# xnT of the output projection: DMA transposes from ScalarE's queue in place of TensorE transposes and VectorE copies

## What was changed

ScalarE issues four transposing DMAs a tile from `xnb` straight to `xnT`, where TensorE transposed into PSUM and VectorE copied out. `xnb` gets four buffers, each with a semaphore. VectorE waits for finished transposes ahead of the sums over `xnT`, and TensorE and GpSimd ahead of the feed-forward stage.

```diff
@@ -133,14 +133,14 @@
 
 
     xnT = [at(0, 32).al("xnT0", [128, NKT, 1024], BF16), at(96, 32).al("xnT1", [128, NKT, 1024], BF16)]
-    RA, RB = at(155, 9), at(196, 9.5)
-    xnb1 = RA.al("xnb1", [128, 512], BF16)
+    RA, RB = at(153, 11), at(196, 9.5)
+    xnb_late = [RA.al(f"xnb{i}", [128, 512], BF16) for i in range(1, 4)]
     boB1 = RA.al("boB1", [128, 512], F32)
     xs2 = RA.al("xs2", [128, 512], F32)
     xs = [RA.al(f"xs{i}", [128, 512], F32) for i in range(2)] + [xs2]
     x_y = [RB.al(f"x_y{i}", [128, 512], F32) for i in range(3)]
     boB = [RB.al("boB0", [128, 512], F32), boB1]
-    xnb = [RB.al("xnb0", [128, 512], BF16), xnb1]
+    xnb = [RB.al("xnb0", [128, 512], BF16)] + xnb_late
     RD = at(164, 32)
     woB = [RD.al(f"woB{i}", [128, NKT, 512], BF16) for i in range(2)]
 
...
@@ -471,6 +471,8 @@
             e.dma_start(wdB[slot][:, s * SEG:(s + 1) * SEG, :],
                         wd4[j, :, s * SEG:(s + 1) * SEG, :]).then_inc(d_wd[slot][s], 16)
 
+        for b in range(4):
+            e.wait_ge(d_xt[b], 64 * 16)
         e.wait_ge(v_s, 64)
         for i in range(3):
             e.wait_ge(d_ss[i], 16 * (22 if i == 0 else 21))
@@ -652,10 +654,6 @@
         for j in range(4):
             for il in range(NT):
                 t = j * 16 + il
-                e.wait_ge(t_xt, t + 1)
-                e.tensor_copy(xnT[il // 8][:, 4 * j:4 * j + 4, (il % 8) * 128:(il % 8 + 1) * 128],
-                              psb[4 + t % 4][:, 0:512].rearrange("p (q t) -> p q t", q=4)
-                              ).then_inc(v_xt, 1)
                 e.wait_ge(g_xs, t + 1)
                 e.wait_ge(a_xb, t + 1)
                 if il == 0:
@@ -668,6 +666,9 @@
                         e.wait_ge(d_wo[(j + 1) % 2], 16 * ((j + 1) // 2 + 1))
                     scale_wo(j + 1, 2 * (il - 8))
                     scale_wo(j + 1, 2 * (il - 8) + 1)
+                if j == 3 and il == 8:
+                    for b in range(4):
+                        e.wait_ge(d_xt[b], 64 * 14)
                 if j == 3 and 8 <= il < 13:
                     sums_b(0, il - 8)
                 if t == 61:
@@ -819,10 +822,16 @@
                              ps[g % 3].rearrange("p (t c) -> p t c", t=4), AF.Identity,
                              bias=bqP[:, m:m + 1]).then_inc(a_q, 1)
         for t in range(64):
+            j, il = t // 16, t % 16
             e.wait_ge(g_xs, t + 1)
-            if t >= 2:
-                e.wait_ge(t_xt, t - 1)
-            e.activation(xnb[t % 2], xs[t % 3], AF.Copy).then_inc(a_xb, 1)
+            if t >= 4:
+                e.wait_ge(d_xt[t % 4], 64 * (t // 4))
+            e.activation(xnb[t % 4], xs[t % 3], AF.Copy).then_inc(a_xb, 1)
+            e.wait_ge(a_xb, t + 1)
+            for q in range(4):
+                e.dma_start(xnT[il // 8][:, 4 * j + q, (il % 8) * 128:(il % 8 + 1) * 128],
+                            xnb[t % 4][:, q * 128:(q + 1) * 128],
+                            transpose=True).then_inc(d_xt[t % 4], 16)
         for i, (m, p) in enumerate(PROBLEMS):
             e.wait_ge(t_m, 7 * i + 1)
             if i >= 1:
@@ -923,21 +932,10 @@
                 token_sum(2 * (m - 3))
                 token_sum(2 * (m - 3) + 1)
 
-        def transposes_xn(t):
-            e.wait_ge(a_xb, t + 1)
-            if t >= 4:
-                e.wait_ge(v_xt, t - 3)
-            for q in range(4):
-                ins = e.transpose(psb[4 + t % 4][:, q * 128:(q + 1) * 128],
-                                  xnb[t % 2][:, q * 128:(q + 1) * 128], idtb)
-            ins.then_inc(t_xt, 1)
-
         e.wait_ge(v_a, 1)
         for j in range(4):
             for il in range(NT):
                 t = j * 16 + il
-                if t > 0:
-                    transposes_xn(t)
                 if il == 0:
                     e.wait_ge(v_wo, j + 1)
                 if t == 0:
@@ -948,8 +946,6 @@
                     ins = e.matmul(ps[t % 4], qT[:, il, k, :],
                                    woB[j % 2][:, k, :], start=(k == 0), stop=(k == NKT - 1))
                 ins.then_inc(t_y, 1)
-                if t == 0:
-                    transposes_xn(0)
 
         def product(i, j, a, b):
             for k in range(8):
@@ -964,7 +960,8 @@
             b_11p22, b_11p12, b_21p22 = sumB[p][:, 0], sumB[p][:, 1], sumB[p][:, 2]
             e.wait_ge(v_wf, m + 1)
             if i == 0:
-                e.wait_ge(v_xt, 64)
+                for b in range(4):
+                    e.wait_ge(d_xt[b], 64 * 16)
                 e.wait_ge(v_s, 64)
             if i >= 2:
                 e.wait_ge(v_c22, i - 1)
```

More of the change, by code:

```diff
@@ L198, in build_program @@
     d_p = [sem("d_p0"), sem("d_p1")]
+    d_xt = [sem(f"d_xt{i}") for i in range(4)]
     d_as, d_aT = sem("d_as"), sem("d_aT")
@@ L219, in build_program @@
     t_q, a_q = sem("t_q"), sem("a_q")
-    v_wo, g_xs, a_xb, t_xt, v_xt, t_y, v_s = (sem("v_wo"), sem("g_xs"), sem("a_xb"), sem("t_xt"),
-                                             sem("v_xt"), sem("t_y"), sem("v_s"))
+    v_wo, g_xs, a_xb, t_y, v_s = (sem("v_wo"), sem("g_xs"), sem("a_xb"), sem("t_y"), sem("v_s"))
     v_b, v_wf, t_m, v_h = sem("v_b"), sem("v_wf"), sem("t_m"), sem("v_h")
```

## What the kernel has to compute

```python
def attn(X):                                  # called with X = xn
    QKV = layernorm(X) @ W_in + b_in
    Q, K, V = split(QKV, 3)
    K, V = rotary(K), rotary(V)
    A = 0.5 * sum(cos_sim(K) * cos_sim(V), over tokens) + 0.5
    return (A[:, None, :] * Q) @ W_out + b_out + X

def ffn(x):                                   # Wg, Wu, Wd = (wq - 128) * scale
    return (silu(x @ Wg.T) * (x @ Wu.T)) @ Wd.T

xn = layernorm(x)
s = attn(xn)
g = silu(ffn(xn))
out = x + s * g
```

## Baseline

| | |
|---|---|
| median of 3 runs | 2874.4 us (2872.18 to 2876.76) |
| profiled execution | 2875.79 us |
| its span, slowest core | 2874.2 us (all cores 2854.3 to 2874.2) |
| PE busy | 2668.0 us, 93% |
| DVE busy | 1255.4 us, 44% |
| ACT busy | 527.3 us, 18% |
| POOL busy | 540.0 us, 19% |
| mean granted TensorE clock, slowest core | 0.974 |
| DMA, whole span | 298.21 MB, mean 104 GB/s |
| output projection, from first to last of its stage | about 770 to 1036 us of the span |

### Profiler output for the unedited kernel

The page is one execution under the profiler, slowest core; times in us unless marked ns, Lnnn a source line. Parts: engine busy times, 40 slices in busy tenths (PEclk is TensorE's granted clock), DMA queues, the critical chain, the costliest instruction groups (busy, mean ns, idle before and its releaser), DMA issues.

```text
span 2874.2 us, 36357 instructions; the slowest of 8 cores (2854.3 to 2874.2 us)
## 1 busy us (share of the span) xinstructions
PE 2668.0 (93%) x12184; PEld 1205.9 (42%) x12432; DVE 1255.4 (44%) x1981; ACT 527.3 (18%) x1028; POOL 540.0 (19%) x517
## 2 busy tenths in 40 slices
PE   5999899989988989999999999999998899999999
PEld 2544344434444434434444444344343344444444
DVE  4832566101144485555555554555556123322322
ACT  3622232211211111211121111112111000000000
POOL 2410000000111223333333333333333100000000
PEclk9999999999999999999999999999999999999999
DMA  7841622444255432323323323324533977674762
GB/s 188 202 85 32 137 68 66 93 119 107 71 145 151 139 80 50 66 53 59 63 49 65 63 48 66 57 54 73 104 61 60 215 203 163 187 219 103 162 156 66
DMA packets 191082, 298.21 MB, mean 104 GB/s; under 512 B 105777, under 2 KB 118193, under 8 KB 182705
## 3 DMA queue, kind: packets, MB, share of 16 engines
q0 software_dynamic: 22032, 114.34, 23.4%
q1 hardware_dynamic: 168866, 181.53, 21.4%
HBM read 343.03 MB, written 67.12 MB: 143 GB/s over the span
## 4 chain that ended last, share of the span: by engine, by line
PE 81%; DVE 7%; DMA 7%; issue 3%; SPq 0%; POOL 0%; ACT 0%; DVEq 0%; ACTq 0%; POOLq 0%
PE ps L956 33%; PE ps L1003 19%; PE ps L919 7%; PE ps L887 7%; PE ps L877 7%; PE ps L948 6%; DVE wsB L645 4%; DMA hT<-h_scr 2%; DMA wvB<-wv 1%; DMA s_scr<-xs 1%; DVE wgB L638 1%; DMA rop<-rope 1%; DVE wuB L638 1%; DMA p_t<-p_scr 1%; PE ps L901 1%
## 5 line engine op out<-in xcount | busy, mean ns | idle before, releaser
L1003 PE MATMUL ps<-wdB,hT 128*128 128x512 bf16 x2759 | 608.7, 380 | 18.4 <-DMA hT<-h_scr 15.4
L956 PE MATMUL ps<-sumB,wsB 128*128 128x512 bf16 x2071 | 467.6, 379 | 2.2
L1003 PEld LDWEIGHTS ps<-wdB,hT 128*128 128x128 bf16 x2816 | 276.2, 98 | 350.7 <-issue 20.9
L956 PE MATMUL ps<-xnT,wsB 128*128 128x512 bf16 x1379 | 326.6, 388 | 1.7 <-issue 0.2
L956 PEld LDWEIGHTS ps<-sumB,wsB 128*128 128x128 bf16 x2112 | 206.7, 98 | 249.1
L956 PE MATMUL ps<-xnT,wuB 128*128 128x512 bf16 x691 | 198.6, 436 | 96.8 <-DVE wsB L645 91.1
L877 PE MATMUL ps<-wkB,xn2T 128*128 128x512 bf16 x1003 | 235.8, 385 | 21.8 <-DMA wkB<-wk 10.2
L887 PE MATMUL ps<-wvB,xn2T 128*128 128x512 bf16 x1000 | 233.2, 382 | 8.9 <-DMA wvB<-wv 7.5
L948 PE MATMUL ps<-woB,qT 128*128 128x512 bf16 x998 | 235.7, 388 | 4.0 <-DVE xnT L656 1.6
L919 PE MATMUL ps<-xn2T,wqB 128*128 128x512 bf16 x1002 | 222.4, 380 | 1.3 <-issue 0.2
L956 PEld LDWEIGHTS ps<-xnT,wsB 128*128 128x128 bf16 x1408 | 142.4, 101 | 181.5 <-issue 27.4
(11 more groups left out here) (91 smaller groups left out, 2192.3 us busy)
## 6 DMA issues: line engine op xcount, KB each, us to landing
wdB<-wd POOLq DMA_DIRECT2D x24, 1408.0 KB, 24.6
wgB<-wg POOLq DMA_DIRECT2D x44, 512.0 KB, 6.0
wuB<-wu POOLq DMA_DIRECT2D x44, 512.0 KB, 8.8
h_scr<-hst SPq DMA_DIRECT2D x176, 128.0 KB, 7.2
hT<-h_scr SPq DMA_DIRECT2D x16, 1408.0 KB, 9.1
x_t<-x SPq DMA_DIRECT2D x16, 1024.0 KB, 8.1
x_y<-x SPq DMA_DIRECT2D x64, 256.0 KB, 3.7
s_scr<-xs SPq DMA_DIRECT2D x64, 256.0 KB, 2.2
```

Source lines behind the costliest of these rows:

```text
L956: ins = e.matmul(bank(i, j), a[:, k, :], b[:, k, :], start=(k == 0), stop=(k == 7))
L1003: ins = e.matmul(ps[t % 8], hT[il][:, k, :], wdB[SLOT_OF[n]][:, k, :], start=(k == order[0] * SEG), stop=(k == order[3] * SEG + SEG - 1))
```

## Timing with the edit

Run time went up by 4.3%.

The changed kernel takes 2999.51 us (median of 4 runs, 2995.21 to 3002.67) against 2875.58 us before (4 runs, 2872.18 to 2877.41): a ratio of 1.0431, 95% interval 1.0413 to 1.0449, so slower by 124 us. Runs in which the cores of a die were held at a lower granted clock are left out of all comparisons here.

A forecast was written before the change was run, and what follows sets the result against it. TensorE bound the output projection before; transposes would pace it at 5.0 us a tile, losing 84 us, with the gain of at most 16 us becoming waiting time. Forecast 2950 us, no exact sum shown; range 2861 to 3090.

The forecast's parts named there:

- TensorE's gain becomes waiting time: Output projection: the time saved on TensorE by dropping its transposes turns into waiting, as the DMA transposes set the pace.
- the transposes slow the stores and loads: Output projection: transposing DMAs also slow the stores and loads that share the DMA engines; no size given.
- The reason for the pace: Output projection: 512 short rows cost a DMA queue 5.0 us, so the transposes pace the stage at 5.0 us a tile.
- The term of 84 us: Output projection: loss over 64 tiles paced by the transposes at 5.0 us instead of 3.68 us, 84 us.
- The gain of at most 16 us: Output projection: removed TensorE transposes save 13 us, VectorE copies over the last eight tiles 3 us; at best 2858 us.
- The other side of the forecast: Output projection: four issues cost about as much as plain ones, all fits under 3.45 us, ending at 2860 us; faster had 0.27.

## Looking back

### Why the prediction was right on the direction, and where its steps missed

**Main cause.** A DMA that transposes holds ScalarE's sequencer for 1.26 us, and no less when it moves half the data, and ScalarE issues four a tile behind its own copy: 0.63 + 5.0 us and the hand-overs make 5.85 us, where TensorE needs 3.45 us for a tile's 16 products. Over 64 tiles the output projection went from 271.2 to 398.0 us, 126.8 us where the whole span grew by 125.6 us, and the kernel from 2875.6 to 2999.5 us (1.0431, interval 1.0413 to 1.0449). With the same data in one transpose of 128 x 512 a tile the kernel took 2843.7 us; in eight of 64 x 128, 3322 us. The time follows the number of transposing instructions. Why one holds the sequencer that long stays open.

**TensorE's gain becomes waiting time: held.** TensorE stood 121.4 us in the stage, and the bias add on VectorE waited 255.8 us for ScalarE's copy. TensorE's granted clock fell too, to 0.80 from 910 to 980 us, where TensorE was busy for only 39.7 of the 70 us, and a product's mean duration was 410 ns where it had been 388. That costs nothing here: none of these products is in the chain of waits of this stage, 89% of which is ScalarE's issues and copies. That the transposes slow the stores and loads held too, by little: 2.2 to 2.6 us and 3.7 to 5.0 us to landing.

**The reason for the pace: wrong.** The prediction took 5.0 us for 512 short rows on a queue, from the store of h_scr (7.2 us to landing) less that of s_scr (2.2 us). A time to landing is not the time for which the issuing engine is held. With plain copies of the very same rows the issues took 0.61 us each and the kernel 2852.6 us. The transposing instruction itself is what costs, and 4 x 1.26 = 5.0 us met the borrowed figure by chance. So the right direction was in good part luck. The Trainium skill, page "Advanced Engine Details and Errata", section "X-Bar Transpose (TRN2)", states that "TRN2 transpose DMAs are as fast as regular DMAs". The runs here agree only roughly for the data (3.6 us to landing against 2.8 us for the plain copy of the same block) and not for the issue (1.26 us against 0.61 us).

**The term of 84 us: too small.** It reckoned 64 x (5.0 - 3.68) and left out ScalarE's copy, which the same prediction had put in line ahead of the issues. With 0.63 us and the hand-overs the tile is 5.85 us, and 64 x (5.85 - 3.68) is 139 us: this term, the pace of a tile on ScalarE, is the one that was mis-sized. That the copy is in line was tested: with GpSimd making xnb instead, the kernel took 2956 us, 43 us less. The stage of the kernel before had 36 us of its own stops and tail over 64 x 3.68 us; that of the changed kernel has 24 us over 64 x 5.85 us, so the net is 127 us and not 139. The forecast of 2950 us was 50 us short. No step of it gives 2950: 2874 + 84 is 2958, and with the 16 us taken off 2942, though by the prediction's own word TensorE's gain turns into waiting time and can't be taken off.

**The gain of at most 16 us: too small by half.** Counted were the transposes and copies themselves. With one wide DMA transpose a tile the kernel gained 32 us, and the stage went from 271.2 to 235.4 us. TensorE runs its instructions in order, and in the kernel before a transpose stood ahead of each product. Twice in the stage a store of xs took over 16 us, as the chain of the kernel before shows, with the transposes first in line behind it:

```profile
825.10 16.46 DMA s_scr<-xs
...
842.63 0.64 ACT xnb L825
...
843.52 0.58 PE ps L931 x4
844.10 0.22 issue
844.32 5.44 PE ps L948 x15
```

The store frees an xs buffer, GpSimd fills it, ScalarE copies it, TensorE transposes it, and only then the next product runs, though its own operands and bank were ready. Such waits made 20.0 us of standing in the stage, and after this one 15 products took 5.44 us where 16 take 3.45: TensorE's granted clock was 0.62 from 843.5 to 850 us, after its stop of 7.06 us, and 1.00 in the ten after. With nothing but products on TensorE its four banks carry it over such a store. Of the 36 us that the stage lost with the wide transposes, 14.5 us are waits of TensorE (27.5 to 13.0 us in all), and 20.0 us are busy time (243.3 to 223.3 us): some 14 us for the transposes themselves, and the rest goes with the granted clock, 0.96 over the stage before and 0.99 with the wide transposes. With the TensorE transposes kept but done two tiles later, and four xnb buffers, the standing at the transposes fell to 2.4 us and the kernel took 2860 us, 15 us less than before. The row of ScalarE's copy before the change, which waited 156.4 us for GpSimd's xs, was there to be followed up.

**The other side of the forecast: right in its condition.** It said that issues as cheap as plain ones would bring everything under 3.45 us a tile. With plain copies ScalarE's tile was 3.25 us, and the kernel indeed ended at 2852.6 us.

### What to carry to other kernels

Count DMA instructions by what they hold of the engine that issues them, and compare one tile's sum, that engine's own arithmetic included, with the pace of the stage; bytes and time to landing do not answer this. Where a transposing DMA pays, make it as wide as it can be: one of 128 x 512 in place of four of 128 x 128 turned a loss of 124 us into a gain of 32 us here. An instruction on the bounding engine costs more than its duration when it waits for a chain that the engine's main work does not need, and here the stop was followed by products at a lower clock: move such work a few tiles later, or off the engine.

### What the runs showed of the hardware

- The hold of a transposing DMA on ScalarE's sequencer did not change with its size between 64 x 128 and 128 x 512 in bf16 (median 1.26, 1.26 and 1.21 us), though the packets on its queue numbered 49152, 40960 and 34816 in these kernels.
- A plain DMA of 128 rows of 256 B held ScalarE for 0.61 us (median, shortest 0.47 us), while in the same stage SyncE's plain stores of xs showed 0.33 us and its loads of x 0.38 us (medians). Whether the engine or the shorter rows make the difference was not tried.
- With one wide transpose a tile the DMA engines were busy 0.95 to 1.01 of the time between 765 and 957 us, against 0.58 to 0.59 in the kernel before, and the store of s_scr landed after 3.6 us where it had been 2.2 us. Neither slowed the kernel. How the packets' times come to be longer was not tried.
- TensorE's granted clock in the kernel before was 0.62 from 843.5 to 850 us, after TensorE had stood for 7.06 us, and 1.00 from 850 to 860 us, with TensorE at work throughout.
